# The last two projection steps, cut into five parts with an epilogue and a store each

**Profiler page.** The page is one execution under the profiler, slowest core; times in us unless marked ns, Lnnn a source line. Parts: engine busy times, 40 slices in busy tenths (PEclk is TensorE's granted clock), DMA queues, the critical chain, the costliest instruction groups (busy, mean ns, idle before and its releaser), DMA issues.

```text
span 1159.0 us, 14429 instructions; the slowest of 8 cores (1157.6 to 1159.0 us)
## 1 busy us (share of the span) xinstructions
PE 1126.4 (97%) x5376; PEld 511.8 (44%) x5376; DVE 640.0 (55%) x597; ACT 268.5 (23%) x292; POOL 86.0 (7%) x170
## 2 busy tenths in 40 slices
PE   3899999999999999999999999999999999999997
PEld 2444444444444444444444444444444444444443
DVE  5641311367646673766467557656673656355565
ACT  4543333311131113111211221122112211121111
POOL 1010000000000000000000000000000000000000
PEclk9999999999999999999999999999999999999999
DMA  9565222244333343343333334344332225554603
GB/s 238 128 138 100 38 37 37 37 82 74 55 69 59 56 81 56 55 82 60 68 55 63 65 55 80 57 73 64 55 73 37 37 37 118 90 105 76 103 38 109
DMA packets 36436, 85.17 MB, mean 73 GB/s; under 512 B 5520, under 2 KB 5648, under 8 KB 36368
## 3 DMA queue, kind: packets, MB, share of 16 engines
q0 software_dynamic: 23040, 41.95, 25.4%
q1 hardware_dynamic: 13328, 42.29, 13.7%
HBM read 117.52 MB, written 8.65 MB: 109 GB/s over the span
## 4 chain that ended last, share of the span: by engine, by line
PE 96%; DMA 3%; DVE 0%; issue 0%; POOL 0%; ACT 0%; SPq 0%; DVEq 0%; ACTq 0%; POOLq 0%
PE slot L313 81%; PE slot L271 14%; DMA ring<-w 2%; DMA xt<-x 1%; PE aux L281 1%; PE aux L263 0%; POOL ring L574 0%; DVE xnT L439 0%; DVE abuf L523 0%; DVE abuf L527 0%; SPq L211 0%; ACT vA L367 0%; ACT std L352 0%; DVE rstd L432 0%; DVE nmr L434 0%
## 5 line engine op out<-in xcount | busy, mean ns | idle before, releaser
L313 PE MATMUL slot<-xnT,ring 128*128 128x512 bf16 x4096 | 885.2, 379 | 1.0 <-ACT vA L367 1.0
L313 PEld LDWEIGHTS slot<-xnT,ring 128*128 128x128 bf16 x4096 | 400.6, 98 | 484.7 <-issue 1.9
L388 ACT ACTIVATE Cb<-slot,bt 128x1024 bf16<-128x1024 f32 x112 | 124.8, 1114 | 661.7 <-PE slot L313 661.7
L487 DVE SCALAR_TENSOR_TENSOR mask<-slot,bt,Mx 128x1024 uint16<-128x1024 f32 x112 | 143.7, 1283 | 165.7 <-PE slot L313 165.7
L500 DVE COPY_PREDICATED Fg<-mask,Cb 128x1024 bf16<-128x1024 uint16 x112 | 137.4, 1226 | 161.6 <-ACT Cb L388 161.6
L271 PE MATMUL slot<-xnT,ring 128*128 128x512 bf16 x768 | 171.4, 382 | 9.8 <-DVE xnT L439 8.1
L574 POOL DMA_DIRECT2D ring<-w x160 | 84.9, 532 | 1010.9 <-PE slot L313 813.0
L490 DVE SCALAR_TENSOR_TENSOR Mx<-slot,bt,Mx 128x1024 f32<-128x1024 f32 x112 | 143.8, 1284 | 12.8 <-DVE mask L487 1.4
L271 PEld LDWEIGHTS slot<-xnT,ring 128*128 128x128 bf16 x768 | 74.3, 98 | 101.4 <-issue 16.8
L448 DVE TENSOR_TENSOR prod<-qk 128x2048 bf16<-128x2048 bf16 x32 | 37.1, 1220 | 104.4 <-ACT qk L367 99.1
L367 ACT ACTIVATE qk<-slot,bt 128x512 bf16<-128x512 f32 x64 | 43.9, 687 | 75.1 <-PE slot L271 75.1
(11 more groups left out here) (31 smaller groups left out, 116.4 us busy)
## 6 DMA issues: line engine op xcount, KB each, us to landing
ring<-w POOLq DMA_DIRECT2D x160, 256.0 KB, 4.2
abuf<-awgt SPq DMA_DIRECT2D x64, 256.0 KB, 4.4
xt<-x SPq DMA_DIRECT2D x16, 512.0 KB, 9.9
xre<-xf SPq DMA_DIRECT2D x16, 512.0 KB, 10.3
out<-abuf SPq DMA_DIRECT2D x16, 512.0 KB, 3.7
awgt<-Aw SPq DMA_DIRECT2D x8, 32.0 KB, 1.9
bt<-btab SPq DMA_DIRECT2D x1, 80.0 KB, 9.2
```

What stands on the lines that cost most here:

```text
L313: mm = e.matmul(ps[:, q * 512:(q + 1) * 512], weight(i)[:, k, :], rows[:, k, tok:tok + 512], start=(k == 0), stop=(k == KC - 1))
L388: e.activation(dst, slot("c", h)[:], AF.Identity, bias=bt[:, col:col + 1]).then_inc(c_out, 1)
L487: e.scalar_tensor_tensor(out=mask[:, n % 2, :], in0=ps[:], scalar=bt[:, col:col + 1], in1=Mx[:, half, :], op0=ALU.add, op1=ALU.is_gt).then ...
```

**Old kernel.**

- median of the runs: 1160.1 us
- profiled execution, its own time: 1160.54 us
- its span, slowest core: 1159.0 us (cores 1157.6 to 1159.0)
- TensorE busy: 1126.4 us, 97%
- VectorE busy: 640.0 us, 55%
- ScalarE busy: 268.5 us, 23%
- mean granted TensorE clock: 0.998 to 0.999 on all cores
- last pieces of the chain that ended last: TensorE 216.42 to 1152.39, VectorE 1152.55 to 1155.24

**Task.**

```python
xn = layernorm(x)                                  # x: 4 x 4096 x 1024
q, k, v = split(xn @ Wqkv.T)                       # attention over the 4 sequences,
s = softmax(scale * q @ k.T) @ v @ Wproj.T + bproj # 16 heads of 64
logits = xn @ sel_w.T + sel_b                      # 8 candidates per output
g = silu(comp_outputs[argmax(logits)])             # comp = xn @ comp_w.T + comp_b
x = x + s * g
```

**Modification.** Steps 14 and 15 become five parts: two of 512 tokens for step 14, then 512, 256 and 256 for step 15. Each part has its own matmuls, semaphore count, gate, addition and store; gate and addition of one part still follow each other on VectorE. The last part writes into the PSUM slot that step 13 used. The first part of each step waits for the store of two steps before, as the step did.

```diff
+LAST_PARTS = [(14, 0, 512), (14, 512, 512), (15, 0, 512), (15, 512, 256), (15, 768, 256)]
+    def last_part(p, at, n):
+        return slot("p", 13)[:, 0:n] if at == 768 else slot("p", p)[:, at:at + n]
...
-        store_rows(e, 14)
-        store_rows(e, 15)
+        for i, (p, at, n) in enumerate(LAST_PARTS):
+            e.wait_ge(out_ok, 15 + i)
+            e.dma_start(out=out_h[7, :, (p - 14) * 1024 + at:(p - 14) * 1024 + at + n],
+                        in_=outs[:, p - 14, at:at + n]).then_inc(o_done[p - 14], 16)
...
+        def last_matmuls():
+            i = PIECE_AT["p", NC - 1]
+            weight_wait(i)
+            for p, at, n in LAST_PARTS:
+                if at == 768:
+                    e.wait_ge(gate_ok, 14)
+                elif at == 0:
+                    slot_wait("p", p)
+                ps, tok = last_part(p, at, n), (p - 14) * 1024 + at
+                for k in range(KC):
+                    mm = e.matmul(ps, weight(i)[:, k, :], attnT[:, k, tok:tok + n],
+                                  start=(k == 0), stop=(k == KC - 1))
+                mm.then_inc(proj_pe, 1)
...
+        def last_epilogue():
+            e.wait_ge(fg_ok, 16)
+            for i, (p, at, n) in enumerate(LAST_PARTS):
+                if at == 0:
+                    e.wait_ge(o_done[p - 14], 16 * 7)
+                    e.wait_ge(xr_in[p - 8], 32)
+                e.wait_ge(proj_pe, 15 + i)
+                e.scalar_tensor_tensor(out=outs[:, p - 14, at:at + n], in0=last_part(p, at, n),
+                                       scalar=bt[:, 159:160], in1=Fg[:, NC - 1, p - 14, at:at + n],
+                                       op0=ALU.add, op1=ALU.mult).then_inc(gate_ok, 1)
+                e.wait_ge(gate_ok, 15 + i)
+                e.tensor_tensor(out=outs[:, p - 14, at:at + n], in0=outs[:, p - 14, at:at + n],
+                                in1=xre[:, p - 8, at:at + n], op=ALU.add).then_inc(out_ok, 1)
```

More of the change, by code:

```diff
@@ L235, in sync_program @@
                 load_rows(e, p + 8)
-        store_rows(e, 14)
-        store_rows(e, 15)
-        e.wait_ge(o_done[0], 16 * 8)
-        e.wait_ge(o_done[1], 16 * 8)
+        for i, (p, at, n) in enumerate(LAST_PARTS):
+            e.wait_ge(out_ok, 15 + i)
+            e.dma_start(out=out_h[7, :, (p - 14) * 1024 + at:(p - 14) * 1024 + at + n],
+                        in_=outs[:, p - 14, at:at + n]).then_inc(o_done[p - 14], 16)
+        e.wait_ge(o_done[0], 16 * 9)
+        e.wait_ge(o_done[1], 16 * 10)
     def load_rows(e, p):
@@ L345, in tensor_program @@
                     e.wait_ge(av_ok, 32)
-                for half in range(2):
-                    half_matmuls("p", 2 * oc + half, attnT).then_inc(proj_pe, 1)
+                if oc < NC - 1:
+                    half_matmuls("p", 2 * oc, attnT).then_inc(proj_pe, 1)
+                    half_matmuls("p", 2 * oc + 1, attnT).then_inc(proj_pe, 1)
+        last_matmuls()
     def scalar_program(e):
@@ L550, in vector_program @@
             for oc in proj_after(h):
-                epilogue(2 * oc)
-                epilogue(2 * oc + 1)
+                if oc < NC - 1:
+                    epilogue(2 * oc)
+                    epilogue(2 * oc + 1)
+        last_epilogue()
     def gpsimd_program(e):
```

**After the run.** The edit hardly moved the run time (-0.14%).

The changed kernel takes 1158.33 us, median, against 1160.07 us for the kernel before in the same runs: a ratio of 0.9986, with a 95% interval of 0.998 to 0.9992. That is 1.7 us (0.15%) less, a small gain, but clear of noise.

The account below looks back on a forecast made before the run. TensorE was taken to bound the kernel up to 1152.4 us, leaving about 6 us to work on. VectorE's last addition 0.7 us later, outweighed by a shorter last store, gave about 0.2 us less: 1159.9 us, range 1158.7 to 1161.0.

Parts of the forecast that it names:

- TensorE ends where it did: Projection matmuls at the kernel's end: same columns, so TensorE was expected to end unchanged, at 1152.4 us.
- VectorE becomes the limit: Tail after the matmuls: VectorE, not TensorE, was to limit it, its last addition ending 0.7 us later, about 1155.9.
- the sum of VectorE's parts: Gates and additions of steps 14 and 15: 3 x 1.75 + 2 x 1.20 = 7.65 us from 1148.32.
- the store: Last store at the kernel's end: 128 KB instead of 512 KB, estimated at 2.0 to 2.2 us instead of 3.0.
- the ways to the slower side: Tail: two ways in which VectorE's extra 0.7 us and more stay in the time, about 1161.0 us.
- step 13's store delays step 15's first part: Start of step 15: step 13's store, 3.4 us at most, holds up its first part; about 1161.0 us.
- the last store keeps nearly its full 3 us: Kernel's end: the smaller store saves little of its 3 us, so the time is about 1161.0 us.

**Why the prediction had the direction and not the size.**

**The main cause.** Behind the last addition the kernel took 3.69 us before and 2.47 us after the change; those 1.22 us are three quarters of the 1.65 us by which the tail became shorter in the traces (means of the 8 cores; the tail runs from the gate of step 13, the last step left whole, to the end of the span). The stores of step 15's parts go out while VectorE still works on the next part, and the last one is small: behind the last addition the slowest core's DMA engines moved about 520 kB before (139 GB/s for 3.76 us) and about 260 kB after (100 GB/s for 2.56 us). With one 512 KB store per step put back, and all else of the change kept, the kernel took 1159.75 us against 1160.03 before: nothing left that stands out from the noise. VectorE's earlier end gives the other 0.43 us, seen in the traces.

**Right: TensorE ends where it did, and VectorE becomes the limit.** TensorE ended 6.75 us after step 13's gate began, on the slowest core, against 1152.37 - 1145.64 = 6.73 before. The last gate started 1.31 us after the last matmul instead of 0.18.

**Wrong: the sum of VectorE's parts.** The prediction took 1.75 us for a part of 512 tokens and 1.20 for one of 256, both with two waits of 0.17 us, and so put the last addition 0.7 us later than before. It came 0.43 us earlier: 9.16 us after step 13's gate instead of the 10.3 that the sum gives (1155.9 - 1145.64). This is the step that failed. The instructions' lengths were nearly right (0.75, 0.69, 0.48 and 0.43 us against 0.72, 0.69, 0.44 and 0.42). The waits were not. The next part's gate has no wait on the addition ahead of it, and where no store holds it starts 0.08 us before that addition ends. A gate and its own addition are 0.11 us apart, not 0.17: the wait for x had been moved away from between them. So parts came every 1.46 and 0.93 us where no store held them up. With a wait on the addition ahead added to every gate, parts came every 1.65 and 1.12 us, and VectorE ended at 9.86 instead of 9.16 us; the time was 1159.03 us. That accounts for 0.70 of the 1.1 us by which the sum was off; the rest is mostly the gaps of 0.11 instead of 0.17 us, less what the gates took longer.

The Trainium skill, page "VectorE: DVE Perf Modes", section "The DRAIN you can't avoid", says that a semaphore between operations in a chain costs nothing extra, and also that a next operation which is not held starts earlier. The trace agrees with the second (0.08 us before the end) and not with the first, as the five waits cost 0.70 us here.

**Right in kind, too small: the store.** The forecast was 0.8 to 1.0 us, from the size of the last store. It is 1.22 us, and the size alone is not the reason. With the same five stores behind whole gates, where step 15's three additions follow each other within 1.36 us, the kernel took 1159.97 us, and 3.51 us were left behind the last addition. So a smaller last store by itself took off 0.18 us, and the rest needs the stores spread out as well: in the changed kernel, the three additions of step 15 end 0.9 us apart, and half of the step's 512 KB has been moved when the last one ends. No run has the stores spread out and the last one large, so what each of the two is worth next to the other is not shown.

The Trainium skill, page "DMA: Bandwidth & Descriptors", section "Anatomy of one DMA — SWDGE (gpsimd) path", gives a transfer on GpSimd's path (these stores are SyncE's) a fixed cost of about 2.0 us plus its bytes at 436 GB/s; by that, an estimate is 2.3 us for 128 KB and 3.2 us for 512 KB. The trace is near it in the changed kernel (2.10 us for the last 128 KB) and in the kernel before (3.32 us for the last 512 KB, both means of the 8 cores), and not where 384 KB are issued just ahead of the last 128 KB (2.90 us).

**Not decisive: the ways to the slower side.** One was that step 13's store delays step 15's first part. It does, on all eight cores: that part's gate starts 0.22 to 0.24 us behind the landing of the store, which makes it 0.15 to 0.50 us late, 0.25 on the mean. Without that, VectorE would have gained about 0.7 us instead of 0.43 (an estimate from these numbers); it lessened the gain and didn't turn it. The other was that the last store keeps nearly its full 3 us. SyncE's last wait fell from 2.9 to 1.7 us, means of the cores; with the stores going out together it was 2.45 us.

**The early signals of the matmuls** carry VectorE's share: with one signal per step instead of one per part, VectorE ended 1.09 us later than in the changed kernel and the kernel took 1159.47 us, though the stores' gain stayed (2.65 us behind the last addition).

**What to carry to other kernels.**

Ask what is still to be transferred when the last engine ends. Here cutting the last pieces paid because the work and its stores were cut together: small stores that became ready together gained nothing that stands out (1159.97 us against 1160.03), and neither did work in parts with whole stores (1159.75). Count waits per dependence, and not per instruction: in a serial sum over an engine's queue, only an instruction that waits for the one ahead of it pays the gap (0.11 us here).

**What was not expected of the hardware.**

Two independent VectorE instructions overlap by 0.08 us in the records, and a wait on the one ahead opens a gap of 0.11 us instead: 0.19 us at each place. The same last store of 128 KB took 2.10 or 2.90 us from issue to landing, means of the 8 cores, by how much was queued ahead of it on the same core.
